# A four-layer graph network: unread products split, index rows as bytes, reset rows from another queue, and the meeting of two passes prepared earlier

### What is the reference?

```python
def _L1_gnn_ref(...):                       # attention by relation r (5 of them)
    e = Qn[tgt] @ a_q + Kn[src] @ a_k       # the lookups: two scalars for each edge
    e = where(e >= 0, e, ALPHA * e)
    e_exp = exp(e_m - segment_max(e_m, tgt)[tgt])
    attn = e_exp / (segment_sum(e_exp, tgt)[tgt] + 1e-10)
    h_prime += segment_sum(Vn[src] * attn[:, None], tgt)
def _L2_gnn_ref(...):                       # typed attention, 8 heads
    scores = (Q[dst] * kt).sum(-1) / sqrt(HD) * mu[:, edge_type].T
    ex = exp(scores - segment_max(scores, dst)[dst])      # first typed pass: scores and maxima
    w = ex / (segment_sum(ex, dst)[dst] + 1e-10)
    agg = segment_sum(V[src] * w[..., None], dst)         # second typed pass: sums
```

### What was edited?

The index rows are also stored as bytes and the lookups and the attention read those. Reset rows are issued by ScalarE. The unread products of a batch are split between two places in the order of TensorE's work, their number unchanged; 14 rather than 28 stand ahead of the second typed pass. Ahead of the meeting TensorE now issues six products and zeroes six banks, SyncE fetches four batches of values and ScalarE four batches of rows. Ten unread products are put behind the sums of the second and third GINE rounds and of the message layer.

```diff
+        slotrow8 = dram("slot_byte_rows", [2, NT, P], U8)
+        row8 = T[1][0:GT, 1024:1280].bitcast(U8)...
+        padded = T[1][0:GT, 1280:1792]...
-        srow = oh[:, :, :, :]....bitcast(BF16)...
+        srow = oh[:, 0:2]....bitcast(U8)...
+        drow8 = ear[:, 0, :].bitcast(U8)...
 # SyncE, ahead of GINE round two
                     sp.wait_ge(dve_made, ends_set)
+                    for q in range(2):
+                        sp.dma_start(slotrow8...[:, q], row8[:, q]).then_inc(rowsd_out, 16)
                     for g in range(NG4):
                         sp.dma_start(resets[g * GT:(g + 1) * GT], ...).then_inc(rowsd_out, 16)
 # SyncE, first typed pass
-            for k in range(4):
-                resets_of(k)
             for k in range(NB):
-                if k >= 8:
-                    resets_of(k - 4)
                 sp.wait_ge(qm.gath[k % 4], 16 * B * (k // 4 + 1))
                 ...
-            for k in range(NB - 4, NB):
-                resets_of(k)
-            join.to("tr_zero")
-            for k in range(NB):
+            sp.wait_ge(qm["node"], NB)
+            def values_back(k):
                 sp.wait_ge(values_out[k % 4], 16 * (k // 4 + 1))
                 ...
+            for k in range(4):
+                values_back(k)
+            join.to("tr_zero")
+            for k in range(4, NB):
+                values_back(k)
 # VectorE, ahead of GINE round two
+                ch(V.tensor_scalar(row8[:, 0], row16[:, 0], 0.0, None, ALU.add))
+                ch(V.tensor_scalar(padded, row16[:, 1], 0.0, 256.0, ALU.is_lt, ALU.mult))
+                ch(tt(padded, padded, row16[:, 1], ALU.add))
+                ch(V.tensor_scalar(row8[:, 1], padded, 0.0, None, ALU.add))
                 dve.sem_inc(dve_made, 1)
 # VectorE, attention (the lookups' line reads srow as before)
-                V.tensor_scalar(oT[:, t.h, 0], drow[:, t.s4], iota_p, None, ALU.is_equal)...
+                V.tensor_scalar(oT[:, t.h, 0], drow8[:, t.s4], iota_p, None, ALU.is_equal)...
 # ScalarE: lookups, attention
-                act.dma_start(srow[:, t.s4], slotrow[:, bass.ds(t.k * B, B), :]...
+                act.dma_start(srow[:, t.s4], slotrow8[:, bass.ds(t.k * B, B), :]...
-                act.dma_start(drow[:, t.s4], slotrow[1:2, bass.ds(t.k * B, B), :]...
+                act.dma_start(drow8[:, t.s4], slotrow8[1:2, bass.ds(t.k * B, B), :]...
 # ScalarE: first typed pass and meeting
-            run(act, [(7, picked), (0, max_rows_in)])
+            def resets_of(t):
+                if t.late(4):
+                    act.wait_ge(qm["scanned"], t.n - 3)
+                act.dma_start(rz[:, t.s4], resets[bass.ds(t.k * B, B)]...).then_inc(resets_in[t.s4], 16)
+            run(act, [(7, picked), (0, max_rows_in), (2, resets_of)])
+            act.wait_ge(qm["onehotT"], NB)
+            for k in range(4):
+                act.dma_start(drow[:, k], slotrow[1:2, k * B:(k + 1) * B, :]...).then_inc(drin[k], 16)
             join.to("tr_zero")
             def tr_rows_in(t):
+                if isinstance(t.k, int) and t.k < 4:
+                    return
 # TensorE
+            wide_b = iota_b[:, :].unsqueeze(1).to_broadcast([P, 4, P])
+            def warm_up(bank, n):
+                for _ in range(n):
+                    M.matmul(ps[:, bank, :]..., iota_b[:, :], wide_b, start=True, stop=True)
                     run(pe, [(2, sums_T), (0, edge_terms)], l)      # GINE rounds two and three
+                    warm_up(3, 10)
+            def busy_after(n, w):
+                return lambda t: keep_busy(n, w)
                 ins.then_inc(qa["sums"], 1)                         # att_sums
-                keep_busy(3, 368)
+                keep_busy(2, 368)
             keep_busy(14, 368)
-            run(pe, [(8, att_sums), (3, att_lookups)], tail=STAY)
+            run(pe, [(8, att_sums), (3, att_lookups), (8, busy_after(1, 368))], tail=STAY)
             run(pe, [(8, max_sums), (2, max_lookups), (4, turn_scores), (6, turn_maxima)])
+            pe.wait_ge(qm["scores"], NB)
+            pe.wait_ge(qm["scanned"], NB)
+            for _ in range(6):
+                M.matmul(ps[:, 2, :]..., iota_b[:, :], iota_b[:, :]..., start=True, stop=True)
+            pe.wait_ge(qm["picked"], NB)
+            pe.wait_ge(qm["onehot"], NB)
+            for z in range(6):
+                M.matmul(ps[:, z, :], zero_b, any_b, start=True, stop=False)
             join.to("tr_zero")
-            for z in range(7):
-                M.matmul(ps[:, z, :], zero_b, any_b, start=True, stop=False)
+            M.matmul(ps[:, 6, :], zero_b, any_b, start=True, stop=False)
                 ins.then_inc(qt["sums"], 1)                         # tr_into
-                keep_busy(9, 176)
-            keep_busy(28, 176)
-            run(pe, [(6, tr_into), (3, tr_lookups)])
+                keep_busy(5, 176)
+            keep_busy(14, 176)
+            run(pe, [(6, tr_into), (3, tr_lookups), (6, busy_after(4, 176))])
             run(pe, [(4, sums(qp, D + 1, pair(D + 1))), (2, nd_mp)])
+            warm_up(0, 10)
```

More of the change, by code:

```diff
@@ L357, in build @@
         keyR = T[1][0:GT, 512:1024]
+        row8 = T[1][0:GT, 1024:1280].bitcast(U8).rearrange("p (w g s) -> p w g s", w=2, g=NG4)
+        padded = T[1][0:GT, 1280:1792].rearrange("p (g s) -> p g s", g=NG4)
         relw = aren[:, 4 * NPAD:4 * NPAD + 2 * NREL * D]
@@ L375, in build @@
         FD = aren[:, 0:2 * NREL * NT].rearrange("p (c t) -> p c t", t=NT)
-        srow = oh[:, :, :, :].rearrange("p a b d -> p (a b d)").bitcast(BF16).rearrange("p (s w c) -> p s w c", s=4, w=2)
+        srow = oh[:, 0:2].rearrange("p a b d -> p (a b d)").bitcast(U8).rearrange("p (s w c) -> p s w c", s=4, w=2)
         ohb = oh[:, 0:2].rearrange("p a b d -> p (a b d)").bitcast(BF16).rearrange("p (s j d) -> p s j d", s=4, j=B)
@@ L379, in build @@
         drow = ear[:, :, :].rearrange("p a c -> p (a c)").bitcast(BF16).rearrange("p (s c) -> p s c", s=4)
+        drow8 = ear[:, 0, :].bitcast(U8).rearrange("p (s c) -> p s c", s=4)
         junk = msg[:, 0:2].rearrange("p h j w -> p h j w")[:, :, :, 0:NCODE]
@@ L661, in _ @@
                     sp.wait_ge(dve_made, ends_set)
+                    for q in range(2):
+                        sp.dma_start(slotrow8.rearrange("w (g p) s -> p w g s", g=NG4)[:, q], row8[:, q]).then_inc(rowsd_out, 16)
                     for g in range(NG4):
@@ L665, in _ @@
                 if l == 1:
-                    sp.wait_ge(rowsd_out, 16 * (2 + NG4))
+                    sp.wait_ge(rowsd_out, 16 * (4 + NG4))
             for r in range(NREL):
@@ L1292, in dst_onehots @@
                     dve.wait_ge(qa["node"], t.n - 1)
-                V.tensor_scalar(oT[:, t.h, 0], drow[:, t.s4], iota_p, None, ALU.is_equal).then_inc(qa["onehotT"], 1)
+                V.tensor_scalar(oT[:, t.h, 0], drow8[:, t.s4], iota_p, None, ALU.is_equal).then_inc(qa["onehotT"], 1)
             ch_w = Steps(dve, qa["chain"], 3)
@@ L1721, in lookup_rows_in @@
                     act.wait_ge(ql["onehotT"], t.n - 3)
-                act.dma_start(srow[:, t.s4], slotrow[:, bass.ds(t.k * B, B), :].rearrange("w t s -> w (t s)").unsqueeze(0)
+                act.dma_start(srow[:, t.s4], slotrow8[:, bass.ds(t.k * B, B), :].rearrange("w t s -> w (t s)").unsqueeze(0)
                               .to_broadcast([P, 2, B * P])).then_inc(srin[t.s4], 16)
@@ L1739, in att_in @@
                     act.wait_ge(qa["onehotT"], t.n - 3)
-                act.dma_start(drow[:, t.s4], slotrow[1:2, bass.ds(t.k * B, B), :].rearrange("w t s -> w (t s)")
+                act.dma_start(drow8[:, t.s4], slotrow8[1:2, bass.ds(t.k * B, B), :].rearrange("w t s -> w (t s)")
                               .to_broadcast([P, B * P])).then_inc(drin[t.s4], 16)
@@ L1821, in max_rows_in @@
                               .to_broadcast([P, B * P])).then_inc(drin[t.s4], 16)
-            run(act, [(7, picked), (0, max_rows_in)])
+            def resets_of(t):
+                if t.late(4):
+                    act.wait_ge(qm["scanned"], t.n - 3)
+                act.dma_start(rz[:, t.s4], resets[bass.ds(t.k * B, B)].rearrange("t h s -> (t h) s")).then_inc(resets_in[t.s4], 16)
+            run(act, [(7, picked), (0, max_rows_in), (2, resets_of)])
+            act.wait_ge(qm["onehotT"], NB)
+            for k in range(4):
+                act.dma_start(drow[:, k], slotrow[1:2, k * B:(k + 1) * B, :].rearrange("w t s -> w (t s)").to_broadcast([P, B * P])).then_inc(drin[k], 16)
             join.to("tr_zero")
@@ L2023, in turn_rows @@
                 ins.then_inc(pe_made, 1)
+            wide_b = iota_b[:, :].unsqueeze(1).to_broadcast([P, 4, P])
+            def warm_up(bank, n):
+                for _ in range(n):
+                    M.matmul(ps[:, bank, :].rearrange("p (j d) -> p j d", j=4), iota_b[:, :], wide_b, start=True, stop=True)
             for l in range(3):
@@ L2262, in _ @@
```

(11 more changed lines are left out.)

### Where does the old version spend its time?

How to read it: one execution, slowest core, us unless ns; L and a number is a source line. 1 busy time by engine, 2 the same in 40 slices (tenths; PEclk the granted TensorE clock), 3 DMA queues, 4 the chain that set the end, 5 groups by cost and what they waited for, 6 DMA issues and landing times.

```text
span 4789.0 us, 84208 instructions
## 1 busy us (share of the span) xinstructions
PE 3045.6 (64%) x20404; PEld 2683.3 (56%) x20405; DVE 2695.7 (56%) x8095; ACT 719.8 (15%) x1742; POOL 2802.6 (59%) x2911
## 2 busy tenths in 40 slices
PE   0000098886777767777664547767776888677776
PEld 0000088885666656666453336546665788566665
DVE  5200088886444444444667966646766566755553
ACT  1000022222111111111210035410000000411111
POOL 2777767774777747777067777047776000077772
PEclk9999999997555555555765579975555899878886
DMA  6333256664323232233386267276666343033332
GB/s 225 77 94 76 75 156 162 159 159 84 91 79 79 79 62 79 79 79 81 84 219 174 85 181 189 70 204 186 187 186 155 112 127 104 18 92 92 92 92 43
DMA packets 619627, 558.51 MB, mean 117 GB/s; under 512 B 234011, under 2 KB 516216, under 8 KB 619384
## 3 DMA queue, kind: packets, MB, share of 16 engines
q0 software_dynamic: 99328, 211.51, 19.3%
q1 hardware_dynamic: 384440, 225.57, 16.4%
q10 hardware_dynamic: 135744, 120.11, 9.2%
HBM read 414.92 MB, written 141.96 MB: 116 GB/s over the span
## 4 chain that ended last, share of the span: by engine, by line
POOL 41%; issue 21%; PE 18%; DVE 9%; DMA 8%; SPq 1%; DVEq 1%; ACT 1%; POOLq 0%; ACTq 0%
POOL ring L821 28%; POOL arena L851 7%; POOL slot_records L807 5%; PE ps L2283 3%; PE ps L2128 3%; PE ps L2150 2%; DMA oh<-slot_rows 2%; DMA arena<-in_edge_attr 2%; DMA ring<-table_gine,idx 2%; DVE arena L867 1%; PE ps L2085 1%; PE ps L2284 1%; DVE oh L867 1%; SPq L612 1%; PE ps L2246 1%
## 5 line engine op out<-in xcount | busy, mean ns | idle before, releaser
L821 POOL DMA_INDIRECT ring<-table_gine,idx x1248 | 1177.6, 944 | 494.5 <-issue 373.4
L821 POOL DMA_INDIRECT ring<-table_msg,idx x416 | 395.6, 951 | 624.0 <-DMA table_msg<-arena 497.5
L867 DVE TENSOR_TENSOR mraw<-ps,ring 128x512 f32<-128x512 f32 x416 | 287.2, 690 | 700.4 <-DMA ring<-table_gine,idx 471.3
L1990 PE MATMUL ps<-oh,msg 128*128 128x128 f32 x1664 | 421.0, 433 | 275.3 <-DVE HA L867 200.5
L867 DVE TENSOR_TENSOR HA<-HA,ps 128x128 f32 (+1 forms) x1664 | 474.5, 285 | 178.1 <-DVE HA L867 149.1
L851 POOL DMA_INDIRECT arena<-table_keys_values,idx x416 | 394.2, 948 | 305.9 <-DVEq L188 175.7
L1957 PE MATMUL ps<-wt,ear 65*128 65x128 f32 x2496 | 515.8, 375 | 83.9 <-DVE mraw L867 66.9
L1990 PEld LDWEIGHTS ps<-oh,msg 128*128 128x128 f32 x1664 | 362.6, 321 | 333.3 <-DVE HA L867 305.5
L1957 PEld LDWEIGHTS ps<-wt,ear 65*128 65x128 f32 x2496 | 477.6, 284 | 104.2 <-DVE mraw L867 71.2
L807 POOL DMA_INDIRECT slot_records<-arena,slotr x400 | 384.9, 962 | 210.0 <-issue 123.5
L842 POOL DMA_INDIRECT HA<-table_rel,idx x320 | 348.9, 1090 | 244.1 <-DMA table_rel<-arena 146.9
(11 more groups left out here) (383 smaller groups left out, 6185.9 us busy)
## 6 DMA issues: line engine op xcount, KB each, us to landing
ear<-edge_attr_T SPq DMA_DIRECT2D x312, 128.0 KB
ear<-slot_rows ACTq DMA_DIRECT2D x312, 128.0 KB
oh<-slot_rows ACTq DMA_DIRECT2D x104, 256.0 KB, 5.6
slot_values<-arena SPq DMA_DIRECT2D x104, 256.0 KB
ring<-slot_values SPq DMA_DIRECT2D x104, 256.0 KB, 3.1
slot_records<-msg SPq DMA_DIRECT2D x32, 650.0 KB, 11.5
arena<-slot_records SPq DMA_DIRECT2D x104, 200.0 KB
edge_attr_T<-arena ACTq DMA_DIRECT2D x104, 192.0 KB
```

Source lines behind the costliest of these rows:

```text
L821: pool.indirect_dma_start(out=ring[:, k % 4, j, 0:width], out_offset=None, in_=table[:, :], in_offset=bass.IndirectOffsetOnAxis(ap=idx[:, ...
L867: return V.tensor_tensor(o, x, y, op)
L1990: ins = M.matmul(ps[:, 4 + t.s4, j * P:(j + 1) * P], msg[:, t.s4, j, 0:D], oh[:, t.s4, j, :], start=True, stop=True)
```

### How fast was the old version?

| what | value |
|---|---|
| median of three runs | 4788.01 us |
| profiled execution, and its span | 4790.7 us, 4789.0 us |
| busy share of the span: PE, DVE, POOL, ACT | 64%, 56%, 59%, 15% |
| chain of waits, largest shares | POOL 41%, issue 21%, PE 18%, DVE 9%, DMA 8% |
| chain, loads of the lookups' rows (oh<-slot_rows) | 2.2% of the span |
| 2400 to 2520 us (lookups): PE, DVE busy, DMA share | 80.36 us, 84.67 us, 0.82 |
| 2880 to 3000 us (attention): PE, DVE busy, clock | 90.91 us, 74.92 us, 1.00 |
| 3360 to 3480 us (first typed pass): POOL busy, clock | 90.93 us, 0.50 |
| 3840 to 3960 us (second typed pass): PE, DVE busy, clock | 104.96 us, 77.16 us, 1.00 |
| 4730 to 4760 us (tail): PE busy, clock | 30.00 us, 0.50 |

### What was expected?

Four stages, each with its own limit: row waits in the lookups, TensorE's issue gaps, the meeting's chain, the clock. Sum -15 - 24 - 10 - 11 - 2 - 8 + 4 = -66 us, so 4722 us; range 4670 to 4772 us.

### What happened to the run time?

The kernel now needs 1.0% less time.

The change takes 4749.28 us (median of five runs, 4739.72 to 4756.7) against 4799.82 us (median of five, 4786.7 to 4806.41): a ratio of 0.9899 with a 95% interval of 0.9875 to 0.9923. The profiled execution of after is the longest of its five, 4756.7 us with a span of 4754.9 us; that of before, 4790.7 us, lies 9 us under the median of its five.

The account below looks back on a forecast made before the run.

Parts of the forecast that it names:

- The split of TensorE's unread products: Last typed pass and attention: four of nine products placed in TensorE's gap ahead of the sums, -24 and -10 us.
- The other terms: Lookups -15 us, meeting -11, warming -2 in the rounds and -8 in the tail, longer preparation ahead of round two +4.
- The lookups: Lookup stage: byte rows halve the transfer and remove most DMA waits, comparisons may slow; -15 us counted.
- 35 us of waits saved: Lookup stage: halving the bytes of the row load takes most DMA waits away, some 35 us.
- 26 us of longer comparisons: Lookup stage: VectorE's comparison with byte input, 506 ns growing by half, costs 26 us.
- The last typed pass: TensorE idles 0.32 us a batch ahead of the edge sums; four unread products, 0.39 us, stand there: -24 us.
- its way to a slower kernel: Byte comparisons double (+53 us lookups, +36 us attention) and split products only displace the gap: about 4845 us; slower 0.06.
- The attention: Attention pass: the same split of unread products gives -10 us; byte rows give nothing, as VectorE has slack.
- slack for longer comparisons: Attention pass: VectorE has slack, so byte rows there count for nothing in the sum.
- The meeting: Typed passes' meeting: last reset rows, zeroing and half the warming products leave the chain; with earlier rows and values about 11 us.
- Warming: Ten unread products speed later products but cost part back, -2 us in all; the tail at clock 0.50 may shorten 8 us.
- Longer preparation ahead of round two: Ahead of round two: longer preparation adds 4 us.

Follow-up runs that it names:

- the four undone kernels: The changed kernel with one part undone each: split, byte rows read, meeting, or ten warming products; ratios to before 0.9922, 0.9916, 0.9915, 0.9928.

### Why the prediction held in direction and range, and where its terms were off

The forecast was 4722 us, 66 us less than the 4788.01 us then known for the kernel before (median of three runs). The medians of five are 4799.82 and 4749.28 us, 50.5 us apart. The range held the time, but the terms did not share the gain as they were put. The split of TensorE's unread products, put at 34 us in two passes, gave about 10 us at most. The other terms, put at 32 us together, came to 37.4 us between the two profiles. The range was 102 us wide, enough for that.

**What made the kernel faster.** No single part did it. The two largest are of about one size. Byte rows in the lookups: with the two-byte rows read again, the lookups took 241.3 us instead of 224.4 us, while the attention became 2.5 us shorter. Ten warming products (unread matmuls) ahead of the tail and of the products of two rounds: without them the tail took 78.8 us instead of 67.2 us, and round three with what follows it 6.3 us longer. Preparing the meeting of the typed passes ahead is third: undone, the stretch from the first gather to the first sum of the second pass took 567.8 us instead of 558.2 us. Each of these kernels is slower than the change by only 0.2 to 0.3% in its median ratio, inside the intervals, so the shares rest on the stages of the traces, one profile each, and not on whole times.

**The lookups, forecast 15 us.** The mechanism was right, and the size too: 238.6 to 224.4 us in the two profiles. But the terms named for it, 35 us of waits saved and 26 us of longer comparisons, leave 9 us and not 15, so the size is in part luck. Measured, VectorE's waits for rows fell from 35.1 to 5.4 us, 29.7 us. The comparison rose from 504 to 780 ns on average, 28.7 us in all, of which 23.8 us show as more busy time, as its record overlaps those of other instructions. These two alone would leave 6 us. The rest is idle time that the prediction did not count: VectorE's other waits in the stage, most of them for TensorE's results, fell by another 8.4 us. The Trainium skill, in "VectorE: DVE Perf Modes", section "What auto-detection actually checks", ties the modes that read two elements at a time from one port to 16-bit tensors; by the table of modes in its section "Side-by-side: where the cycles go for N=2048 bf16" 1024 bytes from one source take two elements a cycle where 16-bit ones take four, an estimate of 267 ns more at 0.96 GHz. The trace agrees: the median went from 486 to 753 ns.

**The last typed pass, forecast 24 us: this step failed.** The prediction read 0.32 us of idle time a batch ahead of the edge sums, called it a gap that products placed there would fill, and counted on four of the nine unread products of a batch for it. The idle time stayed: 33.5 us of issue before, 29.0 us after, and a batch at full clock took 3.057 us against 3.085 us with the nine together again, 3 us in all. The gap is not a shortage of queued work. TensorE's sequencer reads the block numbers into registers twice in each batch, 0.33 us each time, and computes addresses for the products; it reaches the second load only as the last unread products start. In a kernel whose sums used a fixed block, so that this load and their address operations were gone, the batch fell to 2.52 us with the same products, waits and copies, 0.47 of the 0.54 us at the place of the load. The kernel, changed so in this pass and in the attention, took 0.9716 of the time before instead of 0.9899. That is the limit which the split did not touch. The prediction had named such a displaced gap, together with comparisons of twice the length, as its way to a slower kernel; it had not put it into the sum. The Trainium skill puts a floor of about 600 ns under a register load from memory, in "DMA: Bandwidth & Descriptors", section "Latency and other measured facts". Here a load of four numbers from SBUF takes 332 ns in the median, and the measurement decides.

**The attention, forecast 10 us from the split and nothing from bytes.** The pass took 257.2 us before and 256.7 us after, because the two parts work against each other. With the split undone it took 263.4 us, and with the two-byte rows back 254.2 us. So byte rows cost 2.5 us with the split and 6.2 us without it, and the split gives 6.7 us with byte rows and 3.1 us without them. VectorE, busy for 74.92 of 120 us there before the change, was taken to have slack for longer comparisons, and that was not quite true. Why the two depend on each other was not found. These differences stand on one profile each, and four profiles with both parts in place lie between 256.0 and 258.5 us.

**The meeting, forecast 11 us.** The sum came out, 569.0 to 558.2 us. The reset rows, the zeroing of six banks and half of the warming products left the chain as forecast. Behind the last gather this gave 7.1 us in the two profiles, and 8.2 us against the kernel with the meeting undone. The other 3.7 us between the profiles lie in the first pass itself, where nothing was forecast, and only 1.4 us of them go with the meeting undone.

**Warming, forecast 2 us for the rounds and 8 us for the tail.** Right in kind, too small in size. The first sixteen products of round three took 5.37 us instead of 8.38 us, and the ten products ahead of them made the way from the last sum to them only 0.5 us longer. The rounds and what follows them gave 567.8 + 66.4 - 566.3 - 63.9 = 4.0 us between the two profiles, the tail 10.7 us. The tail gets only part of what a full clock would give: it runs at 1.00 for some 15 us and falls back to 0.50 while TensorE is still busy.

**Longer preparation ahead of round two, forecast 4 us against.** This stretch became 2.3 us longer (565.6 to 567.9 us), and it is 3.1 to 4.6 us longer than before in the profiles of the four undone kernels, which all keep that work. No run took the work away alone.

**A term that the prediction did not have.** In the profile of the change the second typed pass began with nine batches at half clock, about 1.7 us longer each, where the profile before had three. The pass was therefore 6.1 us longer in spite of the split. No sign was found that the halved number of products ahead of the pass does it: with 28 again, four batches ran so and the kernel gained nothing, and kernels with 14 had one, six and seven. What decides how long the clock stays low there was not found. Single executions of one kernel differ by up to some 20 us among the five of before and 17 us among the five of after, more than most of the parts.

### What carries over to other kernels?

Idle time named "issue" ahead of a matmul asks for a look at the engine's sequencer before it is filled: if a register load or address arithmetic stands there, products moved into the gap need not fill it (3 us here, where 24 us were forecast), and reading fewer numbers can help; reading them earlier was not tried. When a transfer is what the steps of a loop wait for, halving its bytes can pay even if the engine that reads it gets slower (here 24 us more work against 38 us less idle time). Judge a part of a few microseconds by its own stage in several traces, not by whole times.

### What did the runs show of the hardware that was not expected?

- A register load of four block numbers takes 332 ns on TensorE's sequencer, and it began when only the last queued products were left. Without one of the two in a batch, and without the address operations of its products, the batch was 0.54 us shorter.
- Ten matmuls of 512 columns took 3.06 us ahead of the tail, and the granted clock went from 0.50 to 1.00. In the products that followed it was 1.00 for 10 us (9.75 us of them busy), 0.78 in the next 10 us and then 0.50, with TensorE busy throughout these.
- A comparison of 1024 elements in each partition took 486 ns in the median with 16-bit input and 753 ns with byte input.
- The clock rose between one and nine batches after the start of the same pass in kernels that issue the same sums, at 4.7 us a batch until then and 3.06 us afterwards.
